# Zero products on TensorE: added around the first maxima and in the thin slots, and begun earlier before the output's products

## The chip, the cores and the metric

The kernel runs on one core of a Trainium2 chip. The metric is the device time in microseconds, the median over runs. One more execution was taken with the hardware profiler; its trace is what the rows below are from. In the trace PE is TensorE, DVE VectorE, ACT ScalarE, POOL GpSimd and SP the sync engine, which issues DMAs.

## The reference

One decoder layer on 1024 rows of 128 values, with 16 heads of 8 values each, in float32:

- x = x + causal self-attention of layernorm(x). Queries and keys go through a bottleneck of 32 values (W_dq, W_uq; W_dkv, W_uk, W_uv), then softmax, values, W_o.
- x = x + cross-attention of layernorm(x) on a context of 6404 rows (Wq, Wk, Wv, Wo), softmax over all 6404.
- x = x + a gated feed-forward of layernorm(x), 128 to 384 to 128. Its weights are quantised to 4 bits in blocks of 32. Five times between its steps the whole tensor is rounded to 16-bit integers with a scale taken from its largest absolute value: the input rows, the gate and up products, gate times sigmoid, and that times up. So each of these steps waits for a maximum over the whole tensor.

## The kernel before, in words

Each engine has its own program, and semaphores order them. TensorE's order is written out by hand.

**Start (to about 23 us).** 16 products of zeros (`keep_warm(16, 3)`), layernorm of x, its transposes, the down and up projections. The projected queries and keys are split into bfloat16 parts on VectorE, ScalarE and GpSimd: high part, remainder (semaphores `q_rem`, `key_rem`, one count per half of 512 rows), middle, low. `spread_pair(p)` moves the parts of one pair of heads into the 48-row layout with 3 + 3 products; ScalarE copies its two banks (4 and 7) out (`keys_copied`, `queries_copied`).

**The slots (about 23 to 147 us).** A loop `for d in range(SLOTS)` over 73 slots. A slot can hold, in TensorE's order:

- two `block_scores` (L1540 to L1545, one per slot half): scores of 128 queries against 512, 384, 256 or 128 keys, of which VectorE takes the row maximum (`maximum`, L1093 to L1102). They go round a ring of banks 0, 1 and 2, so a block waits until the maximum of the block three before it is taken (`m_reduced`).
- in slots 1, 5 and 9 the next `spread_pair`
- `neg_rows` in slots 18, 34 and 54: the negated maxima of a set turned for use as extra rows. The sync engine writes them beside the queries (`shift_rows`).
- a `chunk_step` on a chunk of 512 rows of the context: turn (4 transposes), key, value or norm product, in banks 5 and 6. The slots that hold one are `CHUNK_SLOTS`: 0 to 11, 13, 15, 17 to 24 and later ones. Slots 0 and 1 hold the self-attention's values in their place.
- from slot 22 on, one unit of self-attention: `self_scores` into banks 3 and 4, an exponential on ScalarE, and every second slot `self_products`
- from slot 56 on, steps that end the first half of the self-attention and make its cross queries (`half_step`).

Slots 10, 12, 14 and 16 are among those with little on TensorE besides two blocks; 12, 14 and 16 hold no chunk step. A block number is the slot number up to slot 31.

**The passes (about 156 to 914 us).** 824 exponentials on ScalarE, back to back, with scores and products of TensorE behind them. VectorE computes some of the exponentials itself.

**The end.** The last quarter of the cross-attention is projected, then the feed-forward. Gate products (L1887), up products (L1894), then the chain of whole-tensor maxima: `largest` (L1297), `to_all` (L1301, `am_col`), GpSimd's all-reduce (L685, `am_all`), `factor` (L1312, L1313), `rounded` (L1322). ScalarE's roundings count up `act_rounded` in the order rows, gate1, gate2, up0, up1, up2, act2, out0, out1. TensorE waits for `am_col` 5, the fifth and last maximum, streams 14 products of zeros into bank 7 (`keep_warm(14, 7)`, L1896), and then makes the output's 24 products (L1902, two passes each in the trace) in two halves of four tiles. Each half waits for `oq_ready` (VectorE's cast, L1399) and `act_rounded` out0 or out1. VectorE scales each half and adds x (L1404), and the sync engine stores it.

`keep_warm(n, bank)` (L1419 to L1424) issues n products of a 128 x 128 bfloat16 matrix of zeros with 512 columns of zeros into a bank; nobody reads the result.

Of the kernel before, what the change touches and what calls it, by code (L numbers as in the profile page):

```python
# [47 lines left out]
PRE, PRE_UNITS = 4, 32  # L48


SLOTS, HALF_GAP = 73, 4
REDUCED_AT, TURNED_AT, OUT_AT = {16: 0, 32: 1, 52: 2}, {18: 0, 34: 1, 54: 2}, {40: 0, 56: 1}

# [44 lines left out]
ROUNDED = {n: k + 1 for k, n in enumerate(("rows", "gate1", "gate2", "up0", "up1", "up2", "act2", "out0", "out1"))}  # L98


def build(nc, x, ctx, wdq, wuq, wdkv, wuk, wuv, wo_s, wq, wk, wv, wo_x, wg, wu, wd,
# [6 lines left out]
    with st:  # L108
# [3 lines left out]
        def sem(name):  # L112
            return st.enter_context(nc.semaphore(name))
# [100 lines left out]
        s = {n: sem(n) for n in names}  # L214
# [112 lines left out]
        def set_pairs(x):  # L327

            return (0, slice(4 * x, 4 * x + 4)) if x < 2 else (1, slice(2 * x - 4, 2 * x - 2))
# [12 lines left out]
        def unit_behind(d):  # L342

            return d - LEAD
# [13 lines left out]
        def step_behind(d):  # L358

            return STEP_AT[d] if d in STEP_AT else None  # L360

        def block_at(d):

            at = d if d < 2 * PER_SET else d - HALF_GAP
            return at if at < PRE * PER_SET and (d < 2 * PER_SET or at >= 2 * PER_SET) else None
# [1043 lines left out]
        def _(pe):  # L1409
# [9 lines left out]
            def keep_warm(n, bank):  # L1419


                nought = zeros[:].rearrange("p (o n) -> p o n", o=1).to_broadcast([P, 4, P])
                for _ in range(n):
                    mm(ps[:, bank, :].rearrange("p (t n) -> p t n", t=4), zeros[:], nought, start=True, stop=True)  # L1424

            def ring(*event):

                at = RING_PLACE[event]
                if at < 3:
                    pe.wait_ge(s["q_rem"], 2)  # L1430
                    pe.wait_ge(s["key_rem"], 2)
                elif at < len(EARLY):
                    pe.wait_ge(s["m_reduced"], at - 2)
                else:
                    pe.wait_ge(s["m_reduced"], at)
                return ring_bank(*event)
# [51 lines left out]
            def chunk_step(kind, c):  # L1488

                if kind == "values":  # L1490
                    self_values(c)
                elif kind == "turn":
                    chunk_turn(c)
                elif kind == "key":
                    chunk_key(c)
                elif kind == "value":
                    chunk_value(c)
                else:
                    chunk_norm(c)

            def spread_pair(p):

                if p == 0:
                    pe.wait_ge(s["spread_ready"], 1)
                    pe.wait_ge(s["lat_copied_dve"], 1)
                    pe.wait_ge(key_lo[0], 1)
                else:
                    pe.wait_ge(s["keys_copied"], p)
                for m in range(3):
                    last = mm(ps[:, 4, :], spread[0][:, m, p, :], kpart[:, m, halves[0]], start=m == 0, stop=m == 2)  # L1510
                last.then_inc(s["spread_keys"], 1)
                if p == 0:
                    pe.wait_ge(s["lat_copied_act"], 1)
                    pe.wait_ge(q_lo[0], 1)
                else:
                    pe.wait_ge(s["queries_copied"], p)
                for m in range(3):
                    last = mm(ps[:, 7, :], spread[1][:, m, p, :], part[:, m, halves[0]], start=m == 0, stop=m == 2)
                last.then_inc(s["spread_queries"], 1)
# [20 lines left out]
            def block_scores(d, slot):  # L1540

                i, qt, high, n = max_block(d)
                at = ring("block", d, slot)
                mm(ps[:, at, 0:n], QQ[term_rows(slot), qt // 4, i, qt % 4 * P:qt % 4 * P + P],  # L1544
                   KS[term_rows(slot), i, HALF * high:HALF * high + n], start=True, stop=True).then_inc(s["m_scores"], 1)  # L1545

            def neg_rows(x_):

                qb, pairs = set_pairs(x_)
                n = 8 * (pairs.stop - pairs.start)  # L1550
                pe.wait_ge(s["neg_parts"], x_ + 1)
                at = ring("neg", x_)
                for k in range(SPARTS):
                    last = pe.transpose(ps[0:n, at, :].bitcast(bf16)[:, k * P:k * P + P], npart[:, k, 0:n], identb[:])
                last.then_inc(s["m_scores"], 1)
# [14 lines left out]
            def self_scores(u):  # L1570

                if u == 0:
                    pe.wait_ge(s["keys_copied"], SPREAD_PAIRS)
                    pe.wait_ge(s["queries_copied"], SPREAD_PAIRS)
                    pe.wait_ge(s["lines_spread"], 32)
                if u % PER_SET == 0:
                    pe.wait_ge(s["neg_rows"], 16 * 2 * SPARTS * (u // PER_SET + 1))
                if u:
                    pe.wait_ge(s["self_exp"], u)
                unit_scores(u // 2, u, 3).then_inc(s["self_ready"], 1)  # L1580
# [78 lines left out]
            def half_step(steps, at, h):  # L1659

                if at == steps["back0"]:
                    back(0, h, 0)
                if at == steps["back1"]:
                    back(0, h, 1)
                if at == steps["attn_t"]:
                    attention_t(0, h)
                if at == steps["project"]:
                    pe.wait_ge(s["late_w_loaded"], 48)
                    project_out(0, h, w_os)
                if at == steps["norm_t"]:  # L1670
                    norm_t(1, h, half_bank(0, h, "norm_t"))
                if at == steps["query"]:
                    cross_query(h)
                if at == steps["norms"]:
                    query_norms(h)
                if at == steps["flag"]:
                    pe.wait_ge(s["bound_col"], h + 1)
                    mm(ps[0:1, half_bank(0, h, "flag"), 0:P], col[:, h:h + 1], ident[:], start=True, stop=True).then_inc(s["bound_row"], 1)

            pe.wait_ge(s["identb_ready"], 1)  # L1680
            spread_pair(0)
            pe.wait_ge(s["mask_loaded"], 32)
            for d in range(SLOTS):
                block = block_at(d)
                if block == 4 * SPREAD_PAIRS:
                    pe.wait_ge(q_spread[0], 192)
                    pe.wait_ge(ks_spread[0], KLOAD)
                elif block == 2 * PER_SET:
                    pe.wait_ge(q_spread[1], 192)
                    pe.wait_ge(ks_spread[1], KLOAD)  # L1690
                elif d < 4 * SPREAD_PAIRS and d % 4 == 0:
                    pe.wait_ge(s["keys_copied"], d // 4 + 1)
                    pe.wait_ge(s["queries_copied"], d // 4 + 1)
                if block is not None:
                    for slot in range(2):
                        block_scores(block, slot)
                if d % 4 == 1 and d // 4 + 1 < SPREAD_PAIRS:
                    spread_pair(d // 4 + 1)
                if d in TURNED_AT:
                    neg_rows(TURNED_AT[d])  # L1700
                if step_behind(d):
                    chunk_step(*step_behind(d))
                half_step(HALF_STEPS, d, 0)
                u = unit_behind(d)
                if 0 <= u < PRE_UNITS:
                    self_scores(u)
                if u % 2 and 1 <= u // 2 <= PRE_UNITS // 2:
                    self_products(u // 2 - 1)
# [179 lines left out]
            for t in range(3):  # L1888
                if t == 1:
                    pe.wait_ge(s["dve_rounded"], 1)  # L1890
                if t == 2:
                    pe.wait_ge(s["act_rounded"], ROUNDED["gate1"])
                for h in range(2):
                    mm(ps[:, UP_BANK[t] + h, :], wT[:, 3 + t, :], XT[:, halves[h]], start=True, stop=True).then_inc(s["up_ready"], 1)  # L1894
            pe.wait_ge(s["am_col"], 5)
            keep_warm(14, 7)  # L1896
            for t in range(NT):
                if t % 4 == 0:
                    pe.wait_ge(s["oq_ready"], t // 4 + 1)
# [42 lines left out]
```

## Time and profile before

| what | us |
|---|---|
| median of 3 runs | 969.46 |
| the three runs | 968.21, 969.46, 977.59 |
| the profiled execution | 978.38 |
| its span, first to last instruction | 976.60 |
| mean granted clock of TensorE, share of full | 0.956 |
| busy in the span: TensorE, ScalarE, VectorE | 902.3, 846.5, 597.7 |
| at half clock: 25.24 to 38.89, 49.13 to 66.20 | 13.65, 17.07 |
| at half clock: 946.83 to 967.31 | 20.48 |

The profiled execution is one execution, and its own time differs from the median. The granted clock has two levels in this trace, full (2.4 GHz) and half (1.2 GHz). A row of the timeline merges instructions of one kind that follow each other; its length runs from the first one's start to the last one's end, so two rows can overlap a little. The bracket behind a row is the idle time of the engine before it and what ended that.

### The profile page before, as it was taken

The page shows a single profiled execution, that of the slowest core. Times are in us where ns is not written, and L with a number is a line of the kernel's source. Part 1 is how long each engine was busy: PE and PEld are TensorE (multiplying, and loading weights), DVE is VectorE, ACT ScalarE, POOL GpSimd, SP SyncE. Part 2 cuts the span into 40 slices and gives each one's busy share as a digit, 9 for nine tenths or more (in the row PEclk, how much of TensorE's full clock was granted, in tenths as well). Part 3 has the DMA queues.
Part 4 walks back from the last instruction along what each step waited for, and adds up shares of the span by engine and source line. Part 5 has one row for each costly group of instructions (what it writes and reads, how often), then busy time and mean ns, then how long its engine had stood idle before and what let it go on. Part 6 is the DMA issues. An engine that isn't in the chain of part 4 may idle for free. (4 is left out here: it accounts for less than half of the span.)

```text
span 976.6 us, 16230 instructions
## 1 busy us (share of the span) xinstructions
PE 902.3 (92%) x6297; PEld 230.5 (24%) x6308; DVE 597.7 (61%) x1033; ACT 846.5 (87%) x985; POOL 82.3 (8%) x100
## 2 busy tenths in 40 slices
PE   6988977999999999999999999999999999999754
PEld 3443431111111222221212112112111112212223
DVE  6565682222222300026999972799995599999775
ACT  4545636999999999999999999999999999999551
POOL 4553541000000000010000000000000000000000
PEclk9769986999999999999999999999999999999976
DMA  4462311100110000012110110101101011110000
GB/s 109 143 153 56 111 37 50 31 25 26 28 35 21 26 13 1 14 41 45 38 37 26 33 39 13 37 25 38 32 14 44 19 38 31 31 38 9 1 1 21
DMA packets 53787, 37.39 MB, mean 38 GB/s; under 512 B 10428, under 2 KB 52480, under 8 KB 53696
## 3 DMA queue, kind: packets, MB, share of 16 engines
q1 hardware_dynamic: 51000, 31.21, 12.3%
q0 software_dynamic: 1632, 4.92, 1.9%
q8 instruction: 53, 0.87, 0.4%
q10 hardware_dynamic: 1072, 0.15, 0.1%
q14 instruction: 30, 0.25, 0.1%
HBM read 28.31 MB, written 7.87 MB: 37 GB/s over the span
## 5 line engine op out<-in xcount | busy, mean ns | idle before, releaser
L864 ACT ACTIVATE PR<-ps 128x1024 f32<-128x1024 f32 x760 | 698.9, 1250 | 4.3 <-PE ps L1800 4.0
L1587 PE MATMUL ps<-PR,VC 128*18 128x512 f32 x3040 | 402.0, 601 | 0.9 <-ACT PR L864 0.8
L1800 PE MATMUL ps<-QQ,KX 50*128 50x512 bf16 x1520 | 276.5, 385 | 16.8 <-ACT PR L864 4.4
L1800 PEld LDWEIGHTS ps<-QQ,KX 50*128 50x128 bf16 x1520 | 69.4, 93 | 396.7 <-ACT PR L864 369.3
L1100 DVE CUSTOM_DVE_ANT_0 ps<-ps,cmask 128x512 f32<-128x512 f32 (+3 forms) x128 | 60.9, 513 | 80.4 <-PE ps L1544 80.3
L1102 DVE TENSOR_REDUCE mx<-ps 128x1 f32<-128x512 f32 x64 | 42.7, 687 | 75.4 <-PE ps L1544 75.3
L1587 PEld LDWEIGHTS ps<-PR,VC 128*18 128x18 f32 x3040 | 51.0, 96 | 116.0 <-issue 98.4
L1218 DVE TENSOR_SCALAR KS<-ps 128x512 int32<-128x512 f32 x56 | 38.6, 689 | 35.4 <-PE ps L1817 35.4
L1544 PE MATMUL ps<-KS,QQ 48*128 48x512 bf16 (+1 forms) x192 | 50.7, 361 | 6.4 <-DVE mx L1100 2.2
L862 ACT ACTIVATE PR<-ps 128x1024 f32<-128x1024 f32 (+3 forms) x64 | 49.9, 974 | 4.5 <-PE ps L1567 4.5
L1218 DVE TENSOR_SCALAR C<-ps 128x512 int32<-128x512 f32 x56 | 38.6, 689 | 22.5 <-PE ps L1817 22.5
L1817 PE MATMUL ps<-QQ,KX 50*128 50x512 bf16 x112 | 42.1, 376 | 0.0
L1587 PE MATMUL ps<-PR,VS 128*18 128x512 f32 (+3 forms) x384 | 40.3, 492 | 0.0
L1564 PE MATMUL ps<-QQ,KS 50*128 50x512 bf16 (+3 forms) x192 | 31.9, 332 | 7.7 <-ACT PR L820 5.1
L662 POOL TENSOR_SCALAR veps<-moments 128x4 f32<-128x4 f32 x3 | 0.7, 238 | 435.0 <-DVE moments L944 435.0
L1250 DVE SCALAR_TENSOR_TENSOR KS<-YB 128x1024 f32<-128x1024 f32 x28 | 34.0, 1219 | 0.0
L1184 DVE COPY OT<-ps 128x512 f32<-128x512 f32 x2 | 1.4, 693 | 52.5 <-PE ps L1778 52.5
L1232 DVE SCALAR_TENSOR_TENSOR KS<-KS,YB 128x1024 f32<-128x1024 f32 x28 | 33.0, 1222 | 0.0
L1258 DVE SCALAR_TENSOR_TENSOR YB<-KS 128x1024 f32<-128x1024 f32 x28 | 33.0, 1222 | 0.0
L1247 DVE SCALAR_TENSOR_TENSOR YB<-KS 128x1024 f32<-128x1024 f32 x28 | 32.9, 1218 | 0.0
L1424 PE MATMUL ps<-zeros 128*128 128x512 bf16 x41 | 14.9, 536 | 19.4 <-DVE col L1301 18.2
L685 POOL PARTITION_ALL_REDUCE col<-col x5 | 1.8, 356 | 354.7 <-DVE col L1301 354.7
(201 smaller groups left out, 823.4 us busy)
## 6 DMA issues: line engine op xcount, KB each, us to landing
KX<-ctx_k_parts SPq DMA_DIRECT2D x128, 72.0 KB
KX<-ctx_k_parts SPq DMA_DIRECT2D x128, 48.0 KB
ctx_k_parts<-cpart POOLq DMA_DIRECT2D x24, 192.0 KB, 3.1
C<-in_ctx SPq DMA_DIRECT2D x12, 256.0 KB, 3.0
KX<-ctx_k_parts SPq DMA_DIRECT2D x128, 24.0 KB
q_parts<-part SPq DMA_DIRECT2D x4, 384.0 KB, 2.8
QQ<-q_parts SPq DMA_DIRECT2D x24, 64.0 KB
self_k_parts<-kpart SPq DMA_DIRECT2D x4, 192.0 KB, 3.4
```

Source lines behind the costliest of these rows:

```text
L862: act.activation(PR[:, at, :, lo:HALF], ps[:, b:b + 2, lo:HALF], ACT.Exp).then_inc(s["x_exp"], 1)
L864: act.activation(PR[:, at, :, :], ps[:, b:b + 2, :], ACT.Exp, bias=BIAS0, scale=NATURAL).then_inc(s["x_exp"], 1)
L1100: dve.tensor_tensor_reduce(ps[:, at, 0:n], ps[:, at, 0:n], cmask[:, HALF - n:HALF], 1.0, -3.0e38, ALU.add, ALU.max, dst).then_inc(s["m_red ...
L1102: dve.reduce_max(dst, ps[:, at, 0:n], AX.X).then_inc(s["m_reduced"], 1)
L1218: dve.tensor_scalar(VB[j % 2][k][:, a, :].bitcast(i32), ps[:, free_bank(VECTOR[j]), :], BITS0, 0.0, ALU.add, ALU.max).then_inc(s["v_bits"], 1)
L1232: dve.scalar_tensor_tensor(GB[k], GB[k], C2, Y[k], ALU.add, ALU.mult).then_inc(s["v_step"], 1)
L1250: dve.scalar_tensor_tensor(GB[k], Y[k], C1, Y[k], ALU.add, ALU.mult).then_inc(s["v_step"], 1)
L1258: dve.scalar_tensor_tensor(Y[k], GB[k], C3, V[k], ALU.add, ALU.mult).then_inc(s["v_exp"], 1)
L1544: mm(ps[:, at, 0:n], QQ[term_rows(slot), qt // 4, i, qt % 4 * P:qt % 4 * P + P], KS[term_rows(slot), i, HALF * high:HALF * high + n], star ...
L1587: last = mm(ps[32 * c:32 * c + 18, bank, lo:HALF], window, rows[c // 2][:, c % 2, lo:HALF], start=start and e == 0, stop=bool(stop and e = ...
L1800: last = mm(ps[:, b + a, :], KX[head_rows(a), j % 3, 2 * e + k, at:at + P], QQ[head_rows(a), qb, 4 * hb + 2 * e + k, :], start=True, stop= ...
L1817: mm(ps[:, free_bank(g), :], KX[head_rows(a), cross_index(g) // (2 * TILES) % 3, 2 * e + k, at:at + P], QQ[head_rows(a), qb, 4 * hb + 2 * ...
```

## The change

A constant and four calls are added, with two waits, and one call is made smaller:

- before slot 0: a wait for `key_rem` 2 and 4 products of zeros into bank 3
- in slot 0, after its two blocks: 4 products of zeros
- in slots 10, 12, 13, 14, 15 and 16, after the blocks and ahead of the chunk step: 2 products of zeros
- before the output's products: a wait for ScalarE's rounding act2, then 22 products of zeros into bank 7; then, behind the wait for `am_col` 5 as before, 7 in place of 14.

```diff
+THIN_SLOTS = (10, 12, 13, 14, 15, 16)
 SLOTS, HALF_GAP = 73, 4
...
             pe.wait_ge(s["mask_loaded"], 32)
+            pe.wait_ge(s["key_rem"], 2)
+            keep_warm(4, 3)
             for d in range(SLOTS):
...
                 if d in TURNED_AT:
                     neg_rows(TURNED_AT[d])
+                if d == 0:
+                    keep_warm(4, 3)
+                if d in THIN_SLOTS:
+                    keep_warm(2, 3)
                 if step_behind(d):
                     chunk_step(*step_behind(d))
...
+            pe.wait_ge(s["act_rounded"], ROUNDED["act2"])
+            keep_warm(22, 7)
             pe.wait_ge(s["am_col"], 5)
-            keep_warm(14, 7)
+            keep_warm(7, 7)
             for t in range(NT):
```

## Rows read from the trace of the kernel before

**Rows 1.** Page, part 2: the granted clock of TensorE in 40 slices of 24.4 us, in tenths.

```profile
PEclk9769986999999999999999999999999999999976
```

**Rows 2.** Windows between the changes of the clock: from:to, length, busy us (count), PEclk.

```profile
25.24:38.89 13.65, 13.43 (x43) 6.43 (x44) 5.92 (x23) 5.19 (x10) 6.44 (x7) 0.50 0.43 118
38.89:49.13 10.24, 8.80 (x51) 4.91 (x49) 6.98 (x29) 6.60 (x12) 6.92 (x8) 1.00 0.56 173
49.13:66.20 17.07, 15.31 (x50) 7.51 (x51) 10.74 (x46) 5.05 (x10) 8.06 (x9) 0.50 0.63 137
66.20:137.88 71.68, 62.59 (x461) 29.07 (x466) 49.42 (x156) 42.76 (x74) 35.23 (x40) 1.00 0.33 88
...
158.36:165.19 6.83, 6.51 (x28) 0.85 (x28) 0.97 (x2) 5.04 (x6) 0.00 (x0) 0.50 0.01 3
...
926.36:933.18 6.82, 6.30 (x12) 2.40 (x11) 3.07 (x9) 1.32 (x2) 0.35 (x1) 0.50 0.00 1
...
946.83:967.31 20.48, 5.55 (x14) 1.97 (x15) 17.45 (x29) 7.17 (x9) 0.71 (x2) 0.50 0.00 0
```

**Rows 3.** Timeline of TensorE, the first waits: start, length, what, idle before.

```profile
21.49 0.81 PE L1518 MATMUL ps<-part,wT 128*128 128x512 bf16 x3
23.48 0.50 PE L1544 MATMUL ps<-KS,QQ 48*128 48x512 bf16 x2 [1.18 <-DVE XN L986]
25.00 1.88 PE L1485 MATMUL ps<-w_u,OT 32*128 32x128 f32 x8 [1.02 <-ACT YB L750]
```

**Rows 4.** Timeline of VectorE: the remainder that frees bank 3.

```profile
21.94 0.69 DVE L984 TENSOR_TENSOR OT<-ps,kpart 128x512 f32<-128x512 f32 x1
```

**Rows 5.** Windows between starts of slots 0, 4, 8, 12, 16 and 22, columns as rows 2.

```profile
23.48:34.07 10.59, 9.56 (x36) 5.40 (x37) 3.87 (x15) 5.07 (x10) 4.38 (x4) 0.58 0.46 127
34.07:41.58 7.51, 7.29 (x30) 3.25 (x30) 4.28 (x18) 3.80 (x7) 4.89 (x5) 0.68 0.36 101
41.58:47.68 6.10, 5.56 (x31) 2.98 (x31) 4.60 (x21) 4.61 (x9) 4.63 (x5) 1.00 0.78 236
47.68:54.82 7.14, 5.69 (x19) 2.71 (x19) 4.41 (x17) 1.17 (x3) 4.38 (x5) 0.60 0.83 158
54.82:66.34 11.52, 10.30 (x36) 4.90 (x36) 7.82 (x31) 4.11 (x8) 4.84 (x6) 0.51 0.48 124
```

**Rows 6.** Timeline of TensorE: the same key product at either clock.

```profile
42.04 1.13 PE L1462 MATMUL ps<-CT,w_k 128*128 128x512 f32 x2
...
49.62 2.07 PE L1462 MATMUL ps<-CT,w_k 128*128 128x512 f32 x2
```

**Rows 7.** Waits of TensorE from 47 to 57.5: us in total, times, longest.

```profile
PE ps L1544 <- DVE mx L1100: 2.0, 3, 1.0
```

**Rows 8.** Timeline of the sync engine: the issues of the first shift rows.

```profile
59.24 2.49 SPq L246 DMA_DIRECT2D QQ<-nT  x4
```

**Rows 9.** The chain that ended last, the piece of the zeros: start, us, what.

```profile
961.76 5.92 PE ps L1424 x14
```

**Rows 10.** Timeline of the tail, all engines.

```profile
952.68 1.15 ACT L893 ACTIVATE PR<-PR,col 128x1024 int16<-128x1024 f32 x1 [2.42 <-DVE col L1313]
...
961.76 5.92 PE L1424 MATMUL ps<-zeros 128*128 128x512 bf16 x14 [18.20 <-DVE col L1301]
...
963.42 0.69 DVE L1399 CAST PR<-PR 128x1024 f32<-128x1024 int16 x1
...
964.81 0.69 DVE L1399 CAST PR<-PR 128x1024 f32<-128x1024 int16 x1
...
967.52 5.52 PE L1902 MATMUL ps<-wT,PR 128*128 128x128 f32 x48
```

**Rows 11.** Timeline around the first gate products, and a short stream of zeros at full clock.

```profile
921.94 1.67 PE L1424 MATMUL ps<-zeros 128*128 128x512 bf16 x7
...
928.96 7.50 PE L1887 MATMUL ps<-XT,wT 128*128 128x512 f32 x12 [0.52 <-DVE XT L1330]
```

**Rows 12.** Waits of ScalarE from 157 to 166: us in total, times, longest.

```profile
ACT PR L864 <- PE ps L1800: 3.3, 3, 1.3
```

## The prediction

> **What bounds the kernel now.** I began with the page's slices of the granted clock: TensorE has its full clock (2.4 GHz) nearly everywhere, and drops in three places: slices 2 and 3, slices 6 and 7, and the last two [rows 1]. Windows laid between the changes give the sizes: at half clock (1.2 GHz) are 25.24 to 38.89 and 49.13 to 66.20 among the first maxima, 158.36 to 165.19 where the cross attention starts, 926.36 to 933.18 before the gate products, and 946.83 to 967.31 in front of the output's products [rows 2]. In the first two TensorE is busy for 13.4 of 13.7 us and 15.3 of 17.1 us, while VectorE has 5.9 and 10.7: there TensorE is the bound, at half its speed. From about 170 to 914 ScalarE's exponentials run back to back and nothing of this change touches them, so what the start gains is carried to the end.
>
> The timeline shows what came before the first fall: TensorE ends its pair at 22.30 (the row's 21.49 and 0.81), waits 1.18 us for the second half's remainders, does two score blocks and waits 1.02 us for ScalarE; the clock falls at 25.24 [rows 3]. Before the fall at 49.13 stand small blocks and waits for a maximum that frees a bank, 2.0 us in three waits between 47 and 57.5 [rows 7]. In the tail the chain of waits runs through VectorE's reductions, then for 5.92 us through the 14 zero products themselves [rows 9], then the 48 output products.
>
> The sum is made against the profiled execution, 978.38 us (span 976.60 and 1.78 around it). That is 8.9 us above the median of 969.46; one of the three timed runs, 977.59, lies where it lies, the other two at 968 to 969. I read this as the same program with more or fewer such half-clock stretches, which the profile can show for its own execution only.
>
> **The first eight zeros.** The new wait on key_rem 2 ends with the remainder at 22.63 [rows 4]; the blocks behind it wait for q_rem 2 anyway, until about 23.4. Seven zeros at full clock took 1.67 us, 0.24 each [rows 11], so four take 0.96 and end at about 23.65: the first scores come 0.2 us later. I charge 0.2. The four after slot 0 fit into the 1.02 us wait: nothing; without that cover they would cost 0.96. What is queued behind both is the slots' own work alone; bank 3, which they write, is read no more until slot 22, and the second half of the keys has left it by that wait. They fill some 2 us of the 2.2 us that TensorE idled before the clock fell, so I expect no fall at 25.24.
>
> **What a full clock is worth at the start.** Slots 8 to 11, the only such group at full clock, took 6.10 us, with a pair, a turn, a key, a value and a norm step in them [rows 5]. The same key product takes 1.13 us there and 2.07 at half clock [rows 6], so cold TensorE work halves.
> - Slots 0 to 3 took 10.59 us. Their 8.83 us after 25.24 would shrink by at most 4.4 (half). ScalarE's copies of the pair between TensorE's steps become visible, so I take 3.4.
> - Slots 4 to 7 took 7.51; at the pace of slots 8 to 11 they take 6.10: 1.4.
> - Sum 4.8, less the 0.2 above: **4.6 us**. Bounds 0 (the clock falls all the same) and 4.4 + 1.4 = 5.8.
>
> **The twelve thin-slot zeros.** Two in slot 10 and two in each of 12 to 16. At full clock they are 12 x 0.24 = 2.9 us of TensorE, at half clock 12 x 0.42 = 5.1 (14 took 5.92 [rows 10]). The bank waits here are 2.0 us [rows 7], and at full clock TensorE waits for VectorE longer still, since VectorE has 4.41 us of work in slots 12 to 15 and 7.82 in slots 16 to 21 [rows 5].
> - Slots 12 to 15 took 7.14 us; with the key and the value product at full clock they lose 2 x 0.94 = 1.9, of which VectorE's chain takes some back: 1.3 gained.
> - Slots 16 to 21 took 11.52. TensorE's 10.30 would be 5.2, and 0.5 of zeros; VectorE's 7.82 becomes the floor. With about half a microsecond of hand-overs I take 8.4: 3.1 gained.
> - Less 0.3 for zeros that lie in no wait: **4.1 us**. Bounds: 0 gained and 5.1 - 2.0 = 3.1 lost if the clock still falls; at best 1.9 + (11.52 - 7.82) = 5.6.
>
> What is late next: slot 22 needs the shift rows, which the sync engine issues from 59.24 to 61.73 [rows 8] when the first maxima are through. They follow the same slots and move with them; the sync engine's queue ahead of them (the fills of the second half) waits for a turn in slot 6, which moves by over 4 us. I charge nothing, and 1.5 us at the upper end.
>
> **The output's products.** ScalarE's last rounding before the new wait ends at 952.68 + 1.15 = 953.83 [rows 10]. From there 22 zeros stream in a wait of TensorE. In this execution the clock rose at 967.31, 5.6 us after zeros began at 961.76 [rows 2, 10]. With the same delay it rises at 959.4: 13 zeros at 0.42, 9 at 0.24, end at 961.5. The wait on am_col ends at 961.72 as now, the 7 further zeros take 1.67 and end at 963.4 at the latest of these. Now 14 zeros hold the products until 967.52, though the first half of their input is cast at 963.42 + 0.69 = 964.11 and the second at 965.50. After the change the products start at about 964.3 and need no wait for the second half: **3.2 us**. All 48 run at full clock already, so nothing more comes from it. Bounds: if the clock does not rise before them, 22 + 7 zeros at 0.42 end at 966.0, and some products run at half clock: 0; at best 967.52 - 964.11 = 3.4.
>
> **Sum**: 978.38 - 4.6 - 4.1 - 3.2 = 966.5. Two stretches that the change does not touch were at half clock in this execution and lie right after short waits: 158.36 to 165.19, where ScalarE waited 3.3 us for scores [rows 12], and 926.36 to 933.18, where some five of the twelve gate products took twice their time, 5 x 0.43 = 2.1 us of the 7.50 [rows 2, 11]. As everything moves against them, either may go; of the 5.4 us I take 1.5: **965.0 us**.
>
> **The rivals.** A change of 1% is about what a measurement of this kernel can tell from none; 1% is 959.8 to 979.2 here.
> - *One stretch stays cold (0.15).* The thin slots have small products and small waits, and two zeros each may not be enough. 965.0 + 4.1 + 1.0 = 970, with the zeros at half clock.
> - *Only the tail gains (0.05).* The first two stretches stay as they are: 978.38 - 3.2 = 975 in an execution like the profiled one, 966.3 in one like the median.
> - *Zeros on the path (0.05, slower).* In slots 12 to 16 at half clock TensorE is the bound, and the zeros stand in front of the next chunk step. Fully on the path 5.1 + 0.2 us, against 3.2 from the tail: 980.5. It decides from the point at which the clock falls in slots 8 to 12 in spite of them. Against it: TensorE waits 2.0 us there.
> - *All of the cold time halves (0.05, faster).* If TensorE alone set the pace in both stretches, their 13.65 + 17.07 = 30.7 us would give back half, 15.4, in place of 8.7: 978.38 - 15.4 - 3.2 - 1.5 = 958.3. Against it: VectorE's 7.82 us are a floor in slots 16 to 21. The Trainium skill has this as its rule ("TensorE: Matmul & The Clock Gate", on the oscillation of the clock gate): the penalty of throttled time is that time by the share of clock lost, here one half. By that rule the sum is the 958.3 of this rival.
> - *More than my sum (0.15, faster).* The two quick runs of the median may hold the same cold stretches and only differ later: 969.46 - 8.7 - 3.2 = 957.6. Or the floor in slots 0 to 7 is lower than I think and both later stretches go: 966.5 - 5.4 - 2.5 = 958.6. For it: the profile can't say what the quick runs had. Against: the 9 us between them and the profiled run is just what the first two stretches cost.
>
> **How the numbers follow.** My forecast has 0.55, with a range of its own of 961 to 968.5. Everything that ends under 959.8 is the last two rivals: faster 0.2. Zeros on the path is slower, 0.05. The rest is within 1%: 0.75. The range takes in one cold stretch above, and the upper part of the last two below: 959 to 971.
>
> **What would show it.** Right: no half clock between 20 and 130 us; slots 0 to 7 shorter by 5 us and slots 12 to 21 by 4; output products starting some 2.5 us after the last reduction (now 5.8), at full clock. Wrong: a half-clock stretch from about 49 us again, or TensorE idle ahead of slot 22 for the shift rows, which would turn the gain there into a wait.

## The result

The median fell from 969.83 us (20 runs, 967.43 to 978.31) to 965.17 us (20 runs, 962.90 to 969.19): a ratio of 0.9936, with 0.9915 to 0.9956 as its interval. This ratio, like those below, is not the quotient of the two medians, which is 0.9952 here; the interval belongs to the ratio. I had forecast 965.0 in a range of 959 to 971 and given "within 1%" 0.75; both held. The terms of the eight zeros, of slots 12 to 15 and of the tail had their size, that of slots 16 to 21 had not, and a cost that I had not seen took back what an untouched stretch gave.

The 20 runs of before are 12 between 967.4 and 970.3, one at 972.1 and 7 between 974.2 and 978.3; of after, 18 lie between 962.9 and 967.0 and two at about 969. So the change took the upper group away as well as moving the lower one.

The profiled execution of after took 963.64 us (span 961.8, mean granted clock 0.982) against 978.38 (0.956). The slices of its granted clock, to be laid beside [rows 1], and of its DMA queues the one that brings instructions:

```profile
PEclk9999979999999999999999999999999999999997
...
q8 instruction: 53, 0.87, 0.4%
```

The dips of slices 2 and 3, among the first maxima, are gone; one at 120 to 144 us and the last slice remain. Windows over the same slots as in [rows 5], and over the half-clock stretches (from:to, length, busy time and instructions of PE, PEld, DVE, ACT, POOL, clock, DMA share, GB/s):

```profile
23.91:30.39 6.48, 6.48 (x41) 3.70 (x40) 3.58 (x15) 4.60 (x9) 4.20 (x4) 1.00 0.45 117
30.39:36.80 6.41, 5.40 (x29) 2.97 (x29) 4.60 (x21) 4.68 (x9) 5.06 (x6) 1.00 0.62 166
36.80:42.55 5.75, 5.50 (x31) 3.03 (x32) 4.13 (x16) 3.28 (x6) 4.47 (x5) 1.00 0.87 296
42.55:48.32 5.77, 5.50 (x28) 2.54 (x28) 4.64 (x21) 1.82 (x4) 3.64 (x5) 1.00 0.83 143
48.32:58.43 10.11, 8.81 (x38) 4.29 (x39) 7.68 (x33) 4.29 (x8) 5.58 (x6) 0.83 0.54 149
52.76:56.17 3.41, 3.41 (x10) 1.55 (x10) 2.07 (x8) 1.08 (x2) 2.01 (x4) 0.52 0.52 128
936.81:947.05 10.24, 4.64 (x11) 1.65 (x12) 9.58 (x13) 3.11 (x3) 0.36 (x1) 0.51 0.00 0
```

The first five windows are slots 0 to 3, 4 to 7, 8 to 11, 12 to 15 and 16 to 21. At half clock is what the last two show, besides 11.8 to 15.2, 131.3 to 144.9 and 916.3 to 919.8 and the last microsecond. TensorE's timeline at the places that the change touches (start, length, product, count, in brackets its idle time before and what ended it):

```profile
22.96 1.02 PE L1426 MATMUL ps<-zeros 128*128 128x512 bf16 x4 [0.47 <-DVE OT L986]
23.91 0.39 PE L1546 MATMUL ps<-KS,QQ 48*128 48x512 bf16 x2
24.23 1.04 PE L1426 MATMUL ps<-zeros 128*128 128x512 bf16 x4
...
58.43 0.39 PE L1566 MATMUL ps<-QQ,KS 50*128 50x512 bf16 x2 [0.48 <-DMA QQ<-nT]
...
560.07 1.03 PE L1589 MATMUL ps<-PR,VC 128*18 128x512 f32 x3
562.71 1.04 PE L1589 MATMUL ps<-PR,VC 128*18 128x512 f32 x5 [1.61 <-issue]
...
919.28 5.70 PE L1895 MATMUL ps<-XT,wT 128*128 128x512 f32 x12 [0.33 <-DVE XT L1332]
...
942.41 7.27 PE L1426 MATMUL ps<-zeros 128*128 128x512 bf16 x22 [10.32 <-ACT PR L895]
950.28 1.68 PE L1426 MATMUL ps<-zeros 128*128 128x512 bf16 x7 [0.60 <-DVE col L1303]
952.68 5.62 PE L1912 MATMUL ps<-wT,PR 128*128 128x128 f32 x48 [0.72 <-DVE PR L1401]
```

Between these marks the two profiled executions divide as follows:

| stretch | before | after | gained | my term |
|---|---|---|---|---|
| up to slot 0's first scores | 23.48 | 23.91 | -0.43 | -0.2 |
| slots 0 to 3, 4 to 7 | 10.59, 7.51 | 6.48, 6.41 | 5.21 | 4.8 |
| slots 8 to 11 | 6.10 | 5.75 | 0.35 | none |
| slots 12 to 15 | 7.14 | 5.77 | 1.37 | 1.3 |
| slots 16 to 21 | 11.52 | 10.11 | 1.41 | 3.1, less 0.3 for zeros |
| slot 22 to the passes' first scores | 90.00 | 88.33 | 1.67 | none |
| from there to the gate products | 772.62 | 772.52 | 0.10 | part of 1.5 |
| gate products to the output's | 38.56 | 33.40 | 5.16 | 3.2 and part of 1.5 |
| the output's 48 products | 5.52 | 5.62 | -0.10 | 0 |
| sum | | | 14.74 | 13.4 |

The row of slots 16 to 21 ends, as in [rows 5], at the first scores of the self-attention, which stand inside slot 22 and not at its start; this matters further down.

The row of 0.10 hides two things of about 2 us. The half-clock stretch of 158 to 165 is gone, and with it some 2 us that ScalarE had waited there [rows 12]. In return TensorE stops for 1.61 us in the middle of the passes, at 561.1, where the engine's row names no wait ("issue"), and ScalarE, which sets the pace there, waits with it:

```profile
557.23 4.86 ACT L866 ACTIVATE PR<-ps 128x1024 f32<-128x1024 f32 x5
564.11 3.77 ACT L866 ACTIVATE PR<-ps 128x1024 f32<-128x1024 f32 x4 [2.02 <-PE ps L1808]
```

The trace of before has no such stop. This became the second question; the first was which of the edits brought what, given that one and the same kernel shows a different granted clock from one execution to the next: in the session of e5 to e8 the 14 executions of before under 969 us had a mean of 0.970 to 0.973, the nine above 974 one of 0.956 to 0.961.

### The profile page after: what moved, and what is told of

It reads as the page before. It is cut to its first block, busy times and chain, and to the rows that moved or that the text cites. A ratio compares the mean times of both kernels' runs of the same rounds, so it can differ in the third digit from the quotient of the medians.

```text
span 961.8 us, 16300 instructions
## 1 busy us (share of the span) xinstructions
PE 895.2 (93%) x6331; PEld 228.2 (24%) x6343; DVE 597.0 (62%) x1033; ACT 846.4 (88%) x985; POOL 82.4 (9%) x100
## 4 chain that ended last, share of the span: by engine, by line
ACT 54%; PE 20%; issue 19%; DVE 6%; DMA 1%; SPq 0%; POOL 0%; POOLq 0%; another core or an unknown queue 0%; DVEq 0%; ACTq 0%
ACT PR L866 50%; PE ps L1589 6%; PE ps L1808 2%; ACT PR L864 2%; PE ps L1566 2%; PE ps L1569 1%; PE ps L1546 1%; PE ps L1464 1%; DVE ps L1102 1%; ACT PR L822 1%; DVE XN L955 1%; PE ps L1473 1%; DVE col L1299 1%; PE ps L1895 1%; PE ps L1912 1%
## 5 line engine op out<-in xcount | busy, mean ns | idle before, releaser
L1102 DVE CUSTOM_DVE_ANT_0 ps<-ps,cmask 128x512 f32<-128x512 f32 (+3 forms) x128 | 60.8, 513 | 72.9 <-PE ps L1546 72.8
L1426 PE MATMUL ps<-zeros 128*128 128x512 bf16 x76 | 23.8, 461 | 12.6 <-ACT PR L895 10.3
```

Of the source, the lines that this page charges most:

```text
L1102: dve.tensor_tensor_reduce(ps[:, at, 0:n], ps[:, at, 0:n], cmask[:, HALF - n:HALF], 1.0, -3.0e38, ALU.add, ALU.max, dst).then_inc(s["m_red ...
```

## The experiments

The theory: the zeros keep the clock up, and each of the three places (ahead of and in slot 0, thin slots, tail) gives its own term. The rivals: the kernel before has short half-clock stretches in many executions anyway, so that the start gives little; and in the tail it is the earlier start, not the clock, that gains. All kernels compute the reference in full; they differ in zero products and waits alone. The medians of before in the three sessions (e1 to e4, e5 to e8, e9 to e11) were 971.73, 969.60 and 973.07, so the ratios are what to compare; one of the 35 executions in the first of them took 1578.21 us, which I can't explain and which hardly moves a median. "Start" below is slot 0's first scores to the first self-attention scores in slot 22, "way to the passes" from there to the passes' first scores, and "tail" the gate products' start to the output products' end.

### e1, the tail alone

```diff
-            pe.wait_ge(s["key_rem"], 2)
-            keep_warm(4, 3)
...
-                if d == 0:
-                    keep_warm(4, 3)
-                if d in THIN_SLOTS:
-                    keep_warm(2, 3)
```

> Only the tail's edit (wait for act2, 22 zeros, then 7 in place of 14). Theory A (the tail's gain is the same in every execution, the start's only in those that had half-clock stretches there): median 3.2 to 3.4 us under the kernel before, and the spread of before stays, some runs at 971 to 975. Theory B (the start gives most of the median's 4.7 us): 1 to 2 us under before. In the profile the output products start about 2.5 us after the last reduction, against 5.8 before.

Measured: 967.87 us, ratio 0.9963 [0.9939, 0.9988]. Its start has the code of before, and yet looks otherwise in its profiled execution (slots 0 to 3, and the two half-clock stretches of the start):

```profile
24.43:32.74 8.31, 7.29 (x35) 4.00 (x36) 3.58 (x15) 4.84 (x9) 4.38 (x4) 0.79 0.47 129
27.30:30.70 3.40, 3.40 (x11) 1.45 (x10) 1.14 (x4) 1.71 (x3) 1.58 (x2) 0.50 0.51 143
51.20:58.00 6.80, 6.59 (x21) 3.11 (x22) 5.01 (x23) 2.20 (x4) 3.05 (x4) 0.50 0.54 136
```

3.4 and 6.8 us at half clock where [rows 2] have 13.65 and 17.07. Start 35.54 us, against 42.86 in the profile of before and 34.52 in that of after. So the start's code is worth 8.3 us or 1.0, according to the execution of before that one holds it against. Slots 12 to 15 took 5.04 us here, at full clock and without zeros, against 5.77 with them. The output products start 2.4 us behind the last reduction, as expected.

### e2, the start alone

```diff
-            pe.wait_ge(s["act_rounded"], ROUNDED["act2"])
-            keep_warm(22, 7)
             pe.wait_ge(s["am_col"], 5)
-            keep_warm(7, 7)
+            keep_warm(14, 7)
```

> Only the start's edits (8 zeros around slot 0, 12 in the thin slots), the tail as before. Theory A: median 1 to 2 us under before, but all runs within about 4 us of each other, none at 974 or more. Theory B: median 3 to 4 us under before. Profile: slots 0 to 21 take about 34.5 us as after the whole change, against 42.9.

Measured: 967.24 us, ratio 0.9966 [0.9945, 0.9987]. Start 34.13 us with no half clock in it at all, and slots 16 to 21 took 9.73. The stop in the passes is there as well:

```profile
564.48 1.04 PE L1589 MATMUL ps<-PR,VC 128*18 128x512 f32 x5 [1.89 <-issue]
```

The tail, with its old code, took 41.23 us, against 39.02 in after. The tail's zeros are not what stops TensorE in the passes; the 20 zeros of the start are all that is left. By the ratios the start gives 3.3 us and the tail 3.6, together about what the whole gives (6.2); neither of my two theories, which gave one part the larger share, is borne out.

### e3, the first eight alone, and e4, the thin twelve alone

```diff
-                if d in THIN_SLOTS:          # e3: these, and the tail as in e2
-                    keep_warm(2, 3)
...
-            pe.wait_ge(s["key_rem"], 2)      # e4: these, and the tail as in e2
-            keep_warm(4, 3)
-                if d == 0:
-                    keep_warm(4, 3)
```

> Of the start's edits the 8 zeros around slot 0 alone. If the first stretch is kept at full clock by them alone: slots 0 to 7 take 12.9 us instead of 18.1, and the clock falls again near slot 12. Median 0 to 2 us under before, slow runs at 972 to 974 in place of 975 to 978. Rival (the thin slots carry the effect): no difference from before.

> Of the start's edits the 12 zeros in slots 10 and 12 to 16 alone. Forecast: where the clock falls at slot 0, slots 0 to 7 take 18 us as before, and from slot 12 the clock holds; median 0 to 1 us under before. Rival, zeros on the path: in executions that fall to half clock before slot 12 each pair of zeros costs up to 0.84 us, and the kernel is up to 3 us slower than before.

Measured: e3 968.80 us, ratio 0.9976 [0.9955, 0.9996]; e4 971.11 us, ratio 1.0002 [0.9977, 1.0026]. e3's windows before and after 45 us:

```profile
24.00:45.00 21.00, 19.27 (x105) 10.16 (x103) 15.18 (x58) 13.04 (x23) 15.36 (x17) 1.00 0.61 182
45.00:60.00 15.00, 13.90 (x53) 7.16 (x52) 9.89 (x45) 5.61 (x10) 7.32 (x8) 0.54 0.70 147
```

The eight zeros remove the first half-clock stretch and leave the second: it came at 45.7 to 59.4, and slots 16 to 21 took 11.50 us, as before [rows 5]. e4 has 3.4 us of half clock in slots 0 to 3 and one from 54.0 to 60.8 in spite of its zeros. There one key product takes what it took in the slow row of [rows 6]:

```profile
54.76 2.08 PE L1464 MATMUL ps<-CT,w_k 128*128 128x512 f32 x2
```

By themselves the twelve bring nothing that can be measured. In both kernels TensorE stops in the passes for less than in after, 0.25 us in e3 and 1.2 us in e4. In e4 the stop falls on the first product of a group, which also waits for a semaphore, and the profile puts it down to ScalarE:

```profile
570.08 1.05 PE L1589 MATMUL ps<-PR,VC 128*18 128x512 f32 x8 [1.23 <-ACT PR L866]
...
571.50 3.77 ACT L866 ACTIVATE PR<-ps 128x1024 f32<-128x1024 f32 x4 [0.41 <-PE ps L1804]
```

ScalarE loses 0.41 us by it, against 2.02 in after.

### e5 and e6: the first call of zeros shorter, and longer

The length of the stop seemed to go with the number of products ahead of it. These two change that number at 1 to 10 us, far from the slots: e5 is the kernel after with 4 zeros instead of 16 in the first call (8 more than before in all), e6 the kernel before with 28 instead of 16 (12 more).

```diff
-            keep_warm(16, 3)
+            keep_warm(4, 3)      # e5; in e6: keep_warm(28, 3)
```

> The whole change, with the first call of zeros (at 1 us) cut from 16 products to 4. In the profiles of the changed kernel, of the start's edits and of the thin slots' edit TensorE stands still for 1.2 to 1.9 us near 562 us in the middle of a group, with no semaphore, just where an instruction fetch of its queue is under way; the kernel before and the one with the tail's edit alone do not. Theory A (the added instructions move the fetch against the code): with 12 products fewer ahead of it the stall is 0.3 us or less as in the kernel with the first eight, and the kernel is 1.5 to 2 us under the changed one. Rival B (chance of an execution): no difference in median. Rival C (the first zeros matter): the projections around 15 us run longer at half clock, up to 2 us slower.

> The kernel before, with 28 products of zeros in place of 16 in the first call; TensorE has nothing to do there until 11.6 us, so they delay nothing. Theory A (the place of the code): a stall of 1.2 us or more near 570 us that the kernel before does not have, and about 1 to 2 us slower than before. Rival B (chance): no difference from before.

Measured: e5 966.26 us, ratio 0.9938 [0.9910, 0.9967]; e6 972.60 us, ratio 1.0021 [0.9991, 1.0051]. By its interval e6 can't be told from before. The stop is 0.26 us in e5, which has all zeros of after in the slots, and 1.08 in e6, which has none of them (put down to ScalarE, as in e4); e5's row:

```profile
566.79 1.04 PE L1589 MATMUL ps<-PR,VC 128*18 128x512 f32 x5 [0.26 <-issue]
```

So what counts is how many instructions of TensorE stand ahead, not where, and nothing that the zeros do to the clock or to a bank. e5 did not gain in its time what the stop lost in length, since it lost elsewhere. The projections before slot 0 (the four products of `w_d`, 2.68 us in place of 2.27) ran longer at half clock, slot 0 began at 24.31 instead of 23.91, and the first scores of the passes began behind a stop of their own:

```profile
149.23 1.46 PE L1808 MATMUL ps<-QQ,KX 50*128 50x512 bf16 x6 [2.32 <-issue]
```

### e7, the tail without any zeros

```diff
-            pe.wait_ge(s["act_rounded"], ROUNDED["act2"])
-            keep_warm(22, 7)
-            pe.wait_ge(s["am_col"], 5)
-            keep_warm(7, 7)
```

> The whole change, but no zeros at all in front of the output's products. Theory A (the zeros held the products up, and the clock matters too): the products start at the same place as after the change, 2.4 us behind the last reduction, but run at half clock for most of their length, 9 to 10 us in place of 5.6; 3 to 4 us slower than the changed kernel, so about as slow in the tail as before. Rival (only the removal of zeros from the path counts, the clock hardly): within 1 us of the changed kernel.

Measured: 967.00 us, ratio 0.9960 [0.9934, 0.9985], 1.8 us above the kernel after; the two intervals overlap.

```profile
952.38 7.86 PE L1908 MATMUL ps<-wT,PR 128*128 128x128 f32 x48 [20.61 <-DVE PR L1401]
```

The output products start at the same distance from the gate products as in after (33.39 and 33.40 us) but take 7.86 us in place of 5.62, since the clock is at half until 957.1, 4.7 us into them. The tail takes 41.25 us, no less than with the old tail in e2, e3, e4 and e6 (40.55 to 41.80). The zeros of before bought a full clock at the price of standing on the path, and by these lengths to drop them would only have exchanged the one loss for the other. The gain needs both: the start behind the reduction and the clock already up.

### e8, the clock held to the passes

After has 13.7 us at half clock from 131 to 145. This kernel adds 4, 6 and 12 zeros in slots 62, 64 and 71, with the first call cut to 4 (30 products more than before in all).

```diff
+WARM_BEFORE_HALF = {62: 4, 64: 6, 71: 12}
...
+                if d in WARM_BEFORE_HALF:
+                    keep_warm(WARM_BEFORE_HALF[d], 7)
```

> The first call cut to 4 as in the first kernel of this set, and 22 zero products more in TensorE's waits of slots 62, 64 and 71 (4, 6 and 12, into bank 7), where the changed kernel falls to half clock from 131 to 145 us. Theory A (cold stretches on the path cost there too): the query product takes 1.1 instead of 2.1 us and the 12 query spreads 2.8 to 3.2 instead of 4.4; the passes begin 2 to 2.5 us earlier. Rival (VectorE's chain sets the pace there): they begin less than 1 us earlier. The added instructions may bring back the stall near 562.

Measured: 964.67 us, ratio 0.9953 [0.9922, 0.9983]. The half clock there shrinks to 3.4 us (137.4 to 140.8), the mean clock is the highest of all at 0.992, and the twelve products of the spread take 2.76 us. The way to the passes is 0.9 us shorter than in after, 87.40, so the rival (VectorE's chain sets the pace there) holds. The stop is the longest of all:

```profile
142.63 2.76 PE L1772 MATMUL ps<-part,wT 128*128 128x512 bf16 x12
...
562.19 0.39 PE L1811 MATMUL ps<-QQ,KX 50*128 50x512 bf16 x2 [3.05 <-issue]
```

Nearly all of the cold time is gone, and no gain over the change can be shown (the intervals overlap, and so do those of e8 and e5, from one session). Between 24 and 146 us TensorE waits for others whatever its clock: in after 3.0 us for one reduction of VectorE, in e8 1.4 for GpSimd. Of the 0.9 us won on the way, ScalarE gives back 0.4 in the passes, where it waits 2.10 and 0.29 us in place of 2.02, and the shorter first call costs 1.2 us ahead of slot 0 (25.13 against 23.91).

### e9, e10, e11: fewer zeros, and the change again

e9 puts the first call (12 zeros) behind a wait for the layer norm's variance, so that it ends closer to the first transposes, and one zero in place of two in each thin slot: 10 products more than before in all. e10 is the change without the thin slots' zeros. e11 is the change.

```diff
-            keep_warm(16, 3)                 # e9
+            pe.wait_ge(ln[0]["var"], 1)
+            keep_warm(12, 3)
...
-                    keep_warm(2, 3)          # e9: keep_warm(1, 3); e10: no such call
```

> The whole change, with the first call moved from 1.2 us to behind the first half's moments (5.5 us) and cut from 16 to 12 products, and with one zero product in each thin slot in place of two; ten products fewer in all. Theory (the clock is cold from 10 to 17 us only since TensorE idles from 6.7 to 11.6): zeros from 5.7 to 10.8 keep it at full clock into the projections, slot 0 starts at 23.0 to 23.5 instead of 23.9 to 24.6; and with 10 products more than before ahead of the second branch, the stall behind it is under 1 us instead of 1.6. 1 to 2.5 us under the changed kernel, 963 to 964. Rival: one zero per thin slot no longer holds the clock and the second cold stretch eats the gain.

> The whole change without the thin slots' twelve zeros. From the runs so far: the thin zeros cost about 1.1 us in slots 8 to 15 and 1.6 to 2 us at the stall near 562, and gain what a longer half-clock stretch in slots 12 to 21 costs, 1.5 to 3.5 us. Forecast: within 1 us of the changed kernel in the median. Rival (they carry the change, as I predicted with 4.1 us): 3 us or more slower than it.

> The changed kernel once more, unedited, for comparison on the same chip: 965.2, with the stall of 1.6 to 2 us near 562 and no stretch at half clock longer than 7 us between 20 and 130 us.

Measured in one session: e9 963.51 us, ratio 0.9923 [0.9891, 0.9955]; e10 966.66, 0.9945 [0.9919, 0.9971]; e11 965.27, 0.9926 [0.9895, 0.9956]. e9 has its first transposes and projections at a higher clock and begins slot 0 at 22.70 instead of 23.91 (24.80 in e11); its start takes 33.23 us, the shortest of all, with half the thin zeros. The stop is 0.35 us, as eight to ten products more let expect:

```profile
5.66 5.17 PE L1426 MATMUL ps<-zeros 128*128 128x512 bf16 x12 [5.66 <-DVE moments L946]
13.76 1.93 PE L1533 MATMUL ps<-XT,w_d 128*64 128x512 f32 x4
...
564.18 1.05 PE L1590 MATMUL ps<-PR,VC 128*18 128x512 f32 x7 [0.35 <-issue]
```

Its median is the lowest of all, 1.8 us below e11, but the two intervals overlap nearly in full, so that it beats the change is not shown; that it beats the kernel before is. It stops for 2.20 us ahead of the passes' first scores, which e11 does not. e10's half-clock stretch is back at 46.4 to 60.1, its slots 16 to 21 take 11.49, and its stop is 0.28: on the medians the thin zeros are worth 1.4 us, after they have paid for a stop that is 1.4 us longer. With 12 and 9 runs that can't be told from nothing either; the intervals of e10 and e11 overlap for the most part.

### The stop in the passes, all kernels

| products more than before, ahead of it | kernels | TensorE's stop, us | ScalarE's wait behind it, us |
|---|---|---|---|
| 0 | before, e1 | none | none |
| 8 | e3, e5, e10 | 0.25, 0.26, 0.28 | 0.37, 0.40, 0.40 |
| 10 | e9 | 0.35 | none |
| 12 | e6, e4 | 1.08, 1.23 | 0.25, 0.41 |
| 20 | after, e7, e11, e2 | 1.61, 1.61, 1.68, 1.89 | 2.02, 2.02, 2.11, 2.31 |
| 30 | e8 | 3.05 | 2.10 and 0.29 |

The last column is what the kernel pays, since ScalarE sets the pace in the passes: up to 12 products cost it at most 0.4 us, 20 cost it 2.0 or more.

The stop comes shortly behind the second of the branches on data in TensorE's program (the one that chooses a bound in the passes). The Trainium skill ("Runtime: NRT & Kernel Launch", Instruction fetch mechanics) has instructions fetched in sequence in blocks of 16 KiB, a crossing that is mostly hidden, and branches that break this prefetch. The 53 packets and 0.87 MB of the instruction queue, 16 KB each, agree with the block. My reading is that more instructions ahead put the branch closer to a block's end, whose successor is then asked for too late.

Three things in the traces bear it out. In all eleven kernels with the stop TensorE goes on 1.38 to 1.64 us after the end of one packet of that queue: in after the packet runs from 560.27 to 561.23, and TensorE goes on at 562.71. This packet starts at the same place of the work in all eleven, 3.26 to 3.37 us behind the same group of products (`ps<-CT,VC`, at 556.91 in after). And TensorE stops at the same place of the instruction stream: 7547 to 7567 products and weight loads stand ahead in the trace, which may lack a few, whether 8 or 30 products were added. So the request keeps its place in the work, while the place where the next block is needed comes earlier with each product added. That the branch is what ties the request to its place is argued, not shown; no kernel here moves the branch or does without it.

## Why the prediction was right, and where it was not

**The first eight zeros** held: 5.21 gained in slots 0 to 7 against 4.8, and 0.43 lost ahead of them against 0.2, 0.18 of it because the products before ended that much later. e3 alone has the first stretch gone. "Copies become visible", by which I had taken 3.4 in place of 4.4 for slots 0 to 3, was wrong: TensorE is busy for 6.48 of their 6.48 us, and they gave 4.11. Slots 4 to 7 gave 1.10 where I had taken 1.4, and the sum hid both.

**Slots 12 to 15** held (1.37 against 1.3), and the thin zeros' price at full clock can now be read. Slots 8 to 11 and 12 to 15 took 5.42 and 5.04 us in e1 without zeros and 5.75 and 5.76 in e4 with them: 1.05 us, where I had charged 0.3.

**Slots 16 to 21 is the term that was mis-sized**: 3.1 forecast, 1.41 measured. To see why, the window of [rows 5] must be cut in two, since it runs to slot 22's first self-attention scores (66.34 in before) and slot 22 itself begins with its blocks at 65.56.

| kernel | slot 16 to slot 22's first block | from there to the self-attention's scores |
|---|---|---|
| before | 10.74 | 0.78 |
| after | 9.15 | 0.96 |
| e2, e5, e8, e9, e11 | 7.58 in each | 2.15, 1.77, 1.57, 1.89, 1.86 |

In the five kernels that have no half clock here the slots themselves gained 3.16 us, and with before's 0.78 behind them they would come to 8.36: my 8.4 was right in size for the slots, though that it is VectorE's work which sets them is not shown by it. Two things stand against the forecast. The first: in after the clock fell again at 52.76, inside these slots, for 3.4 us, and that is the 1.57 between 9.15 and 7.58 ("two zeros each may not be enough" was the rival, and came true for a part). The second: the steps of slot 22 do not come sooner with the slots. In e2 TensorE waits for a norm product, whose squares GpSimd writes until 57.88 (the row says "issue"), and then for the shift rows:

```profile
56.59 0.48 PE L1546 MATMUL ps<-KS,QQ 48*128 48x256 bf16 x2
56.84 1.04 POOL L646 TENSOR_TENSOR YB<-cpart 128x512 bf16<-128x512 bf16 x1
57.98 0.38 PE L1481 MATMUL ps<-YB,headsum 128*128 128x512 bf16 x1 [0.91 <-issue]
58.74 0.39 PE L1566 MATMUL ps<-QQ,KS 50*128 50x512 bf16 x2 [0.39 <-DMA QQ<-nT]
```

I had named the shift rows as the next thing late and charged them at nothing; they held TensorE for 0.48 us in after. GpSimd's squares I had not named.

**The stretches that the change does not touch** were taken at 1.5 of 5.4 us and gave 3.8: 2.0 at 158 to 165 and 1.80 at the gate products (7.50 us in [rows 11], 5.70 now). With 0.35 in slots 8 to 11 and 1.67 on the way to the passes, 4.3 us more came than I had summed. The latter varies without any edit near it: 90.00 in before and 88.33 in after, but 90.29 in e1, 88.24 in e6 and 91.14 in e5. I can't ascribe it to the change. Part of it is of the kind that the passes show: in before TensorE waits 1.48 us for its first scores there, in after 0.69, and before's wait ends 1.5 us after a packet of the instruction queue, as the stops of e1, e4, e5 and e9 do at this place. My list of the stretches at half clock also left one out, which is on this way and in the slices 6 and 7 of [rows 1]; in after it is 13.65 us long:

```profile
137.88:154.95 17.07, 12.47 (x30) 3.85 (x31) 9.85 (x34) 3.97 (x8) 6.28 (x8) 0.50 0.18 50
```

**The stop of 2.0 us was not in the sum at all.** I had asked of each zero which wait covers it, and not what its instructions do to those behind. It cancels the stretch of 158 to 165 so exactly that the totals alone would have shown neither.

**Luck.** The sum of 13.4 us came near the 14.7 between the two profiles because 1.7 too much in slots 16 to 21 and the stop's 2.0 stood against 4.3 too little in stretches that I had not edited. And 965.0, which was worked out for the execution profiled, met the median of 965.17 to 0.2 us only because the execution profiled of after, at 963.64, lies below its own median.

**The tail** held in size (3.26 gained against 3.2: 3.36 sooner, 0.10 longer products). The clock rose at 947.05, 4.6 us behind the first zero, where I had taken 5.6; the products start 2.4 us after the last reduction, 950.28, where I had said 2.5. That size is one execution's. In the other kernels with the old tail it took 40.55 to 41.80 us and in those with the new one 38.74 to 39.06, so 2.5 us on the mean is what these show of its worth; the profile of before had the longest at 44.08. The ratio of e1 gives 3.6 us with an interval of 1.2 to 5.9.

**The spread of before.** I wrote that the 9 us between its quick runs and the profiled one are "just what the first two stretches cost". e1 and e6, whose slots have no zeros, show it to be nearly so: their starts take 35.54 and 35.46 us in place of 42.86, 7.3 less, in executions of 966.46 and 966.41 us. The granted clock of before's own executions goes the same way. So the rival "the quick runs hold the same cold stretches" has fallen, as far as these two kernels stand for before, and the low level of 965 came from summing against the execution that had everything to lose. It also means that most of the 14.7 us between the two profiles is not what a typical run gains: the medians moved by 4.7 to 7.8 us.

**The remaining rivals.** "All of the cold time halves" gave 15.4 us for the first two stretches, by the rule of the Trainium skill ("TensorE: Matmul & The Clock Gate", on the oscillation of the clock gate). Here the slots 0 to 21 gained 8.3 with 3.4 of the 30.7 us of half clock left, and with none left, in e2, 8.7: the rule says three quarters more than that. The zeros' own price (1.05) and the waits of slot 22 (1.4 more in e2 than in before) are a part of the difference, and the rest fits VectorE's pace in some of the slots. "Only the tail gains" and "zeros on the path" fell with e2 and with the windows, though e4 shows how near the latter is: twelve zeros without the eight ahead of them gained nothing.

## What to carry to other kernels

Filler work for the clock is paid for in three ways: its time where no wait covers it, its place in front of work that is ready (here 14 zeros of 5.92 us in front of the output products), and its instructions, which here lengthened a stop hundreds of microseconds later (12 products more cost at most 0.4 us there, 20 cost 2), so put in as few as keep the clock up and look behind every branch for a stop that the profile calls "issue". Where a kernel's clock differs from one execution to the next, a single profile of it is one draw: sum against that execution, but judge what a typical run gains by how cold the others are. A cold stretch is worth removing only in so far as TensorE sets its pace: e8, which holds the clock almost everywhere (0.992), is not shown to be faster than the change (0.982). And where a group of steps is made shorter, look at what the step behind it needs (here squares of GpSimd and rows by DMA), since those need not come sooner.

## What the runs showed of the hardware

- A stop of TensorE shortly behind a branch on data, which grows from nothing to 3.05 us as 0 to 30 products are put ahead of it, wherever they are put, and which ends 1.38 to 1.64 us after a 16 KB packet of the instruction queue.
- The first such branch, ahead of the passes, is followed by a stop of 2.06 to 2.57 us in e1, e4, e5 and e9, which ends 1.5 to 1.6 us after such a packet, and by none in after, e2, e3, e6, e7, e8, e10 and e11. The number of products does not tell these apart (e5 has it and e3 with the same number has not), and what does stays open.
- The start's code of before, with the same data, spends 10.2 us at half clock between slot 0 and 66 us (in e1) or 30.7 (in before). What in an execution decides this was not tried.
